# A mixture-of-experts slot list: positions found by repeated top-8 instead of by index search over running counts

## What was changed

The mask is written as 32-bit floats instead of bf16. PE transposes it into bank 6 (experts of the first 512 tokens on partitions 0 to 63, of the last 512 on 64 to 127) and sums, for partitions 64 to 127, how many of the first 512 tokens each expert has. DVE multiplies the transposed mask by a descending constant `desc`, so that earlier tokens have larger values, and appends 48 columns made from the sum for the later half. Six rounds of `max` (the eight largest) with `match_replace` by zero between them (five) pull out the 48 largest values in order. The two halves are put together on 64 partitions with a copy and two operations, and spread. The constants `tri`, `minus1` and three columns go; `desc` of 1024 columns comes. The reciprocal `wr1` stands after round 1 instead of round 2, and the start of `val1`'s tail is cleared on GpSimd ahead of time.

```diff
-        tri = const[:, K_TRI:K_MINUS].bitcast(BF16)
-        minus1 = const[:, K_MINUS:K_HALF].bitcast(BF16)
-        half_sign, half_least, half_base = (const[:, K_HALF + i:K_HALF + i + 1] for i in range(3))
+        desc = const[:, K_DESC:K_DESC + N]
...
-        mk1 = at(o + 3 * 512, NT * E1 // 2).bitcast(BF16).rearrange("p (t e) -> p t e", e=E1)
+        sc1, sb1, tm1, mk1, w1 = (at(o + i * 512, NT, E1) for i in range(5))
...
             g.memset(zrow, 0.0).then_inc(S("zeros_ready"), 1)
+            g.memset(val1[0:E1, CHUNK:CHUNK + CAP], 0.0).then_inc(S("zeros_ready"), 1)
...
-            dve.wait_ge(S("counts1_done"), 1)
-            step(v.tensor_copy(want1, bank[7][:, 0:CAP]))
-            dve.wait_ge(S("counts1_done"), 2)
+            dve.wait_ge(S("mT_done"), 1)
+            v.tensor_tensor(val1[:, 0:CHUNK], bank[6][:], desc[:, 0:CHUNK], ALU.mult)
+            dve.wait_ge(S("mT_done"), 2)
+            dve.wait_ge(S("zeros_ready"), 2)
+            step(v.tensor_tensor(val1[E1:P, CHUNK:CHUNK + CAP], bank[2][E1:P, 0:CAP], iota[E1:P, 0:CAP], ALU.subtract))
             for r in range(CAP // 8):
-                last = v.max_index(place1[:, 8 * r:8 * r + 8].bitcast(U32), want1[:, 8 * r:8 * r + 8],
-                                   last_two[:, 0:CHUNK + CAP])
-                if r == 2:
+                step(v.max(vhalf[:, 8 * r:8 * r + 8], val1))
+                if r < CAP // 8 - 1:
+                    step(v.match_replace(val1, vhalf[:, 8 * r:8 * r + 8], val1, 0.0))
+                if r == 1:
                     dve.wait_ge(S("ws1_ready"), 1)
                     step(v.reciprocal(wr1, ws1))
                     v.engine_nop().then_inc(S("wr1_ready"), 1)
-                    dve.wait_ge(S("counts1_done"), 3)
-                    v.tensor_scalar(here1, bank[2][:, 0:CAP], half_sign, half_least, ALU.mult, ALU.is_ge)
-            step(last)
-            step(v.scalar_tensor_tensor(here1, place1.bitcast(U32), half_base, here1, ALU.add, ALU.mult))
-            v.tensor_tensor(spreadv, here1.unsqueeze(1).to_broadcast([P, GE, CAP]), ingroup.unsqueeze(2).to_broadcast([P, GE, CAP]),
-                            ALU.mult).then_inc(S("spreadv_ready"), 1)
+            step(v.tensor_copy(vlate, vhalf[E1:P, :]))
+            step(v.scalar_tensor_tensor(vlate, vhalf[0:E1, :], 0.0, vlate, ALU.is_equal, ALU.mult))
+            step(v.scalar_tensor_tensor(v48, vlate, LATE, vhalf[0:E1, :], ALU.mult, ALU.add))
+            v.tensor_tensor(spreadv, v48.unsqueeze(1).to_broadcast([E1, GE, CAP]), ingroup.unsqueeze(2).to_broadcast([E1, GE, CAP]),
+                            ALU.mult).then_inc(S("v48_ready"), 1)
             dve.wait_ge(S("slotT_done"), 1)
             step(v.tensor_scalar(tokf.rearrange("p (g t) -> p t g", t=GT), bank[4][:, 0:ST].rearrange("p (t g) -> p t g", t=GT),
-                                 float(N), float(N), ALU.add, ALU.min))
+                                 -1.0, float(N), ALU.mult, ALU.add))
...
-            pe.wait_ge(S("shg_ready"), 2)
-            pe.wait_ge(S("ctok1_ready"), 3)
-            for bk in (bank[7], bank[2]):
-                mm(bk[:, 0:CAP], ident, iota[:, 1:1 + CAP], start=True, stop=False, skip_group_check=True)
             pe.wait_ge(S("mk1_ready"), 1)
             for i in range(NT // 2):
-                last = mm(bank[7][E1:P, 0:CAP], mk1[:, 2 * i, :], minus1, start=False, stop=(i == NT // 2 - 1), skip_group_check=True)
-            last.then_inc(S("counts1_done"), 1)
+                last = tr(bank[6][:, i * P:(i + 1) * P], mk1[:, 2 * i:2 * i + 2, :].rearrange("p h e -> p (h e)"), ident)
+            last.then_inc(S("mT_done"), 1)
+            pe.wait_ge(S("ctok1_ready"), 3)
             for i in range(NT // 2):
-                last = mm(bank[6][:, i * P:CHUNK], mk1[:, 2 * i:2 * i + 2, :].rearrange("p h e -> p (h e)"), tri[:, 0:CHUNK - i * P],
+                last = mm(bank[2][E1:P, 0:CAP], mk1[:, 2 * i, :], iota[:, 1:2].to_broadcast([P, CAP]),
                           start=(i == 0), stop=(i == NT // 2 - 1), skip_group_check=True)
-            last.then_inc(S("counts1_done"), 1)
-            for h in range(2):
-                for i in range(NT // 2):
-                    last = mm(bank[2][E1 * h:E1 * (h + 1), 0:CAP], mk1[:, 2 * i, :], minus1,
-                              start=False, stop=(i == NT // 2 - 1), skip_group_check=True)
-            last.then_inc(S("counts1_done"), 1)
-
-            pe.wait_ge(S("spreadv_ready"), 1)
+            last.then_inc(S("mT_done"), 1)
+
+            pe.wait_ge(S("v48_ready"), 1)
+            pe.wait_ge(S("shg_ready"), 1)
             for t in range(GT):
...
+    k[:, K_DESC:K_DESC + N] = (N - np.arange(N) - CHUNK * (p[:, None] >= E1)) / np.where(p[:, None] < E1, 1.0, LATE)
```

More of the change, by code:

```diff
@@ L59 @@
 LOW = -1e30
+LATE = 1024.0
 E2, R2, H2 = 8, 16, 704
@@ L71 @@
 E4_TOP = 2.0 ** 128 / 465.0
[L74 to L77, removed]
+K_ID, K_IOTA, K_DESC = 0, P, P + N
+K_CAUS = K_DESC + N
 K_TAB = K_CAUS + P
@@ L125, in build @@
         rows1 = sb("rows1", [P, RRING, 2, C], F32R)
-        bank = [ctx.enter_context(nc.psum_tensor(f"bank{i}", [P, CHUNK], F32)) for i in range(6)]
-        last_two = ctx.enter_context(nc.psum_tensor("bank67", [P, 2 * CHUNK], F32))
-        bank += [last_two[:, 0:CHUNK], last_two[:, CHUNK:2 * CHUNK]]
+        bank = [ctx.enter_context(nc.psum_tensor(f"bank{i}", [P, CHUNK], F32)) for i in range(8)]
         scratch = nc.dram_tensor("token_rows", [N + 1, ROW], F32, kind="Internal").ap()
@@ L142, in build @@
         emask = const[:, K_EM:K_EM + ST * E1].rearrange("p (t e) -> p t e", e=E1)
-        ingroup, ofgroup = const[:, K_PL:K_PL + GE], const[:, K_PL + GE:K_PL + 2 * GE]
+        ingroup, ofgroup = const[0:E1, K_PL:K_PL + GE], const[0:E1, K_PL + GE:K_PL + 2 * GE]
         def at(off, *dims, rows=P, buf=None):
@@ L185, in build @@
         xg = at(o, XRING, ROW)
-        sc1, sb1, tm1, w1 = (at(o + i * 512, NT, E1) for i in (0, 1, 2, 4))
-        mk1 = at(o + 3 * 512, NT * E1 // 2).bitcast(BF16).rearrange("p (t e) -> p t e", e=E1)
+        sc1, sb1, tm1, mk1, w1 = (at(o + i * 512, NT, E1) for i in range(5))
         hi4, lo4 = at(o + 2560, 64, 4), at(o + 2816, 64, 4)
@@ L193, in build @@
         shg = at(o, N, rows=F1)
-        spreadv = at(o + N, GE, CAP)
-        place1, here1, want1 = (at(o + N + GS + CAP * i, CAP) for i in range(3))
+        val1 = at(o + N, CHUNK + CAP); vlate = at(o + N + CHUNK + CAP, CAP, rows=E1)
+        spreadv = at(o + N + CHUNK + 2 * CAP, GE, CAP, rows=E1)
         wsel = at(o + N, GT, E1); o += 2 * N
@@ L206, in build @@
         ws1, wr1 = at(o, NT), at(o + 8, NT); o += 16
+        vhalf = at(o, CAP); v48 = at(o + CAP, CAP, rows=E1); o += 2 * CAP
         tokf, toki, wslot = at(o, ST), at(o + ST, ST), at(o + 2 * ST, ST); o += 3 * ST
+        m8d = at(o, 8, rows=E1); o += 8
         assert o <= AC, o
@@ L1889, in constants @@
     k[:, K_PL:K_PL + GE] = (p[:, None] % GE == np.arange(GE))
-    k[:, K_PL + GE:] = (p[:, None] % E1 // GE == np.arange(GE))
+    k[:, K_PL + GE:] = (p[:, None] // GE == np.arange(GE))
     return k
```

## The computation

```python
E, K, H, F = (64, 6, 256, 96)
CAP = 2 * (T * K // E)                      # 48
flat_e = topk_ids.reshape(-1)
order = jnp.argsort(flat_e)
se = flat_e[order]
pos = jnp.arange(Tn * K) - jnp.searchsorted(se, se, side='left')
tok = order // K
valid = pos < CAP
slot = jnp.where(valid, pos, CAP)
buf = jnp.zeros((E, CAP + 1, H), x.dtype).at[se, slot].set(x[tok])[:, :CAP]
h = silu(einsum('ech,ehf->ecf', buf, w_gate)) * einsum('ech,ehf->ecf', buf, w_up)
out = jnp.einsum('ecf,efh->ech', h, w_down)
gathered = out[se, jnp.minimum(pos, CAP - 1)] * valid
return segment_sum(gathered * w, tok, num_segments=Tn)
```

## Where the time went without the edit

| | |
|---|---|
| median of 3 runs | 456.5 us (454.85 to 459.44) |
| the profiled execution | 456.5 us, span 454.7 us |
| PE busy | 400.9 us (88%) |
| DVE busy | 360.4 us (79%) |
| ACT busy | 215.9 us (47%) |
| POOL busy | 108.5 us (24%) |
| mean granted TensorE clock | 0.968 |

### One profiled run, no edit

One profiled execution on the slowest core, in us unless ns is written; L12 is line 12 of the kernel. 1 busy time (PEld: TensorE's weight loads), 2 busy tenths in 40 slices (PEclk: granted clock), 3 DMA queues, 4 the chain that ended last, 5 costly groups with the idle time before them and its releaser, 6 DMA issues.

```text
span 454.7 us, 5110 instructions
## 1 busy us (share of the span) xinstructions
PE 400.9 (88%) x1680; PEld 216.3 (48%) x1680; DVE 360.4 (79%) x663; ACT 215.9 (47%) x398; POOL 108.5 (24%) x76
## 2 busy tenths in 40 slices
PE   0988999989988597998999999999999999998673
PEld 0433454677834255675677773444444344433220
DVE  4999969885989679897997879617986966449995
ACT  2864655563236645656774683521111141157780
POOL 1000004200000233343220000047684844540000
PEclk9999899989999599999999999999999999999897
DMA  7930000550039328775677530350000000000011
GB/s 278 396 155 1 2 0 0 210 196 0 1 129 322 104 64 222 209 237 159 214 232 241 215 116 1 138 233 0 1 0 0 0 0 1 1 0 0 1 48 46
DMA packets 12251, 47.45 MB, mean 104 GB/s; under 512 B 2897, under 2 KB 5434, under 8 KB 9794
## 3 DMA queue, kind: packets, MB, share of 16 engines
q1 hardware_dynamic: 11074, 43.20, 27.0%
q0 software_dynamic: 1152, 3.93, 3.8%
HBM read 44.76 MB, written 2.37 MB: 104 GB/s over the span
## 4 chain that ended last, share of the span: by engine, by line
PE 45%; DVE 29%; issue 14%; POOL 5%; DMA 4%; ACT 2%; POOLq 0%; DVEq 0%; SPq 0%
PE bank L1710 7%; PE bank L1697 6%; POOL arena L391 5%; PE bank L1574 4%; PE bank L1742 3%; PE bank L1739 3%; PE bank L1446 3%; DMA arena<-token_rows,arena 2%; PE bank L1355 2%; PE bank L1665 2%; PE bank L1490 2%; PE bank L1478 2%; PE bank L1629 1%; DMA vecs<-in_vecs 1%; DVE ekT L1319 1%
## 5 line engine op out<-in xcount | busy, mean ns | idle before, releaser
L676 ACT ACTIVATE early<-bank 128x512 f32<-128x512 f32 (+1 forms) x24 | 14.3, 597 | 86.0 <-PE bank L1710 76.6
L1574 PE MATMUL bank<-onehot,rows 128*128 128x512 f32 x192 | 52.4, 413 | 0.0
L1244 DVE TENSOR_TENSOR early<-early,bank 128x512 f32<-128x512 f32 (+1 forms) x24 | 16.4, 685 | 37.8 <-ACT early L676 34.3
L391 POOL DMA_INDIRECT arena<-token_rows,arena x24 | 30.6, 1275 | 54.4 <-PE bank L1612 48.5
L1710 PE MATMUL bank<-arena 128*128 128x512 f32 (+1 forms) x96 | 42.2, 600 | 0.1
L1574 PEld LDWEIGHTS bank<-onehot,rows 128*128 128x128 f32 x192 | 34.7, 193 | 10.3 <-issue 3.5
L1697 PE MATMUL bank<-cT,arena 128*128 128x512 f32 x80 | 37.9, 596 | 0.0
L402 POOL TENSOR_TENSOR early<-early,arena 128x512 f32<-128x512 f32 (+1 forms) x12 | 20.1, 1672 | 62.4 <-DMA arena<-pair_weights 55.6
L408 POOL TENSOR_TENSOR early<-early,arena 128x512 f32<-128x512 f32 x10 | 22.3, 2232 | 29.6 <-DVE early L1244 29.6
L1063 DVE TENSOR_SCALAR onehot<-const,arena 128x1024 fp32r<-128x1024 f32 x24 | 18.0, 754 | 10.7 <-PE bank L1574 10.3
L1710 PEld LDWEIGHTS bank<-arena 128*128 128x128 f32 (+1 forms) x96 | 15.7, 181 | 22.6 <-issue 21.2
(11 more groups left out here) (367 smaller groups left out, 858.9 us busy)
## 6 DMA issues: line engine op xcount, KB each, us to landing
arena<-in_w_gateup SPq DMA_DIRECT2D x16, 768.0 KB
arena<-in_w_down SPq DMA_DIRECT2D x8, 768.0 KB
arena<-in_wq SPq DMA_DIRECT2D x1, 2048.0 KB
arena<-in_wo SPq DMA_DIRECT2D x1, 2048.0 KB, 7.7
const<-in_const SPq DMA_DIRECT2D x1, 1688.0 KB, 10.7
arena<-in_w_upgate SPq DMA_DIRECT2D x1, 1408.0 KB, 5.8
kT<-in_kT SPq DMA_DIRECT2D x2, 512.0 KB, 4.9
xT<-in_xT SPq DMA_DIRECT2D x1, 1024.0 KB, 7.9
```

The source lines that it names most:

```text
L391: g.indirect_dma_start(xg[:, t % XRING, :], None, scratch[:, :], bass.IndirectOffsetOnAxis(ap=toki[:, t:t + 1].bitcast(U32), axis=0)).then ...
L1574: return mm(bank[2 * ct + ch][:], rows1[:, i % RRING, part, ct * P:(ct + 1) * P], onehot1[:, t, ch * CHUNK:(ch + 1) * CHUNK], start=False, ...
```

## Forecast, written ahead of the run

The prediction took one serial chain from mask through DVE search to gather as setting the time; 3.9 us for the search, 0.6 us in front and 0.3 us behind made 4.8 us more: 461.2 us, between 458.6 and 464.5.

## Measured

Change in run time: +1.4%.

The kernel after takes 463.35 us, median of 20 runs (459.04 to 467.25); before, on the same chips, 456.4 us (452.6 to 459.44). The ratio is 1.0136, with a 95% interval from 1.0111 to 1.016: slower, by 5.1 to 7.3 us, 6.2 us in the middle.

What follows compares the result with a forecast made beforehand.

Steps and rivals of the forecast that it cites:

- one serial chain through DVE, PE and GpSimd sets the time here: From mask to first gather: PE and GpSimd have nothing to do meanwhile, so a longer search moves everything behind it.
- each search would become a maximum and a replacement, serial: On DVE: six maxima and five replacements, each waiting for the last, 8.8 us with the reciprocal, 3.9 us more.
- In front: Before the maxima: product from a PSUM bank and small subtraction added, copy gone, transposes hidden; 0.6 us more.
- behind: After the maxima and replacements: two more small operations, 0.3 us more.
- the larger constants load under slack: The 380 KB of further constants load early, under slack; no time added.
- its clock was already low in this gap and rises again before the gathered rows arrive, so I add nothing: PE, waiting longer for the slot list: its clock recovers before the gathered rows arrive; nothing added.
- the way to the other side: Not slower: the expert loop takes back about 4 us, kernel stays at 457.0 us; within 1%: 0.41, faster: 0.03.

## Looking back

### Why the prediction of 461.2 us held in its range and fell short by over a microsecond

The main cause of the measured outcome, 6.2 us slower (ratio 1.0136, 1.0111 to 1.016), is the chain of maxima and replacements on DVE, which stands between the expert mask and the first gather and which no other work hides. That stretch grew from 9.54 us to 14.70 us, by 5.16 us. With the five replacements left out it fell to 10.51 us and the ratio to 1.0045. The kernel before, with seven more index searches in the same place and nothing else changed (5.28 us more in that stretch), came out at 1.0094 in one run and at 1.0111 in another, in which after, side by side with it, had 1.0129.

- That one serial chain through DVE, PE and GpSimd sets the time here: right. The extra time on DVE went through to the end; the kernel before with the added searches (the delayed kernel from here on) lost 4.3 to 5.1 us of its 5.3 us of delay in the median (1.0094 and 1.0111 times 455.5 us).
- That each search would become a maximum and a replacement, serial: right in kind, short in size. The prediction put 0.74 us to a maximum, 0.84 us to a replacement and 0.2 us to the reciprocal, 8.8 us in all. Measured start to start: 0.78 us (0.76 us and 0.02 us of issue), 0.83 us and 0.26 us, 9.1 us in all, 4.2 us over before instead of 3.9 us. The maximum itself took 745 ns, where scaling from 8 and 64 columns had given 660 ns, or 0.74 us with an allowance for its end: that scaling was from the spacing of operations that did not wait for one another. At 64 columns these start every 140 ns but last 209 ns each, and a chained operation shows its whole length.
- In front 0.6 us more was forecast and 0.59 us measured; behind, 0.3 us and 0.37 us. Together 4.8 us forecast, 5.16 us measured. (On the 456.5 us of before, 4.8 us gives 461.3 us, not 461.2 us; nothing hangs on it.)
- That the larger constants load under slack: right, as far as the time shows. Loaded into the kernel before and not used, they gave 0.998 (0.9949 to 1.0012).
- The step that failed is "its clock was already low in this gap and rises again before the gathered rows arrive, so I add nothing". In after PE began to turn the list at 157.57 us and the clock rose at 165.3 us, 7.8 us later; before, 5.9 us had passed. The gathered rows were there by 165.7 us, but PE was still at the products queued ahead of them, until 167.4 us, and the expert products began 9.44 us after the first gather, not 8.53 us. With eleven filler products keeping PE busy through the wait it was 7.87 us, and the ratio 1.0101 instead of 1.0129 to 1.0136. But the delayed kernel had 7.91 us in one execution and 9.20 us in another, as its clock rose after 4.7 us and after 7.3 us. So no fixed size can be given: over the 7.9 us that the gather allows, the stage took 0 to 1.5 us more, and as before itself had 0.6 us of this in its trace, a term from 0.6 us less to 0.9 us more should have stood in the sum and its range. The Trainium skill, in "TensorE: Matmul & The Clock Gate", section "What's actually happening", says of a kernel's start that the number of products at the lower clock is "run-variable" and depends on the phase of the gate. The 4.7 us and 7.3 us of one kernel show such a variation in the middle of a kernel.
- That the expert loop behind might take 4 us back, its weight loads being in flight sooner relative to it, was the way to the other side. In the traces some came back: first to eighth gate/up took 89.7 us in after, 91.9 us before. Most of it goes with the clock as well. In the second expert group PE of the kernel before fell to the lower clock level, and after stayed at the higher; here the rows of before and then those of after (timeline of PE: start us, us, engine, line):

```profile
179.31 1.02 PE L1566 MATMUL bank<-const,arena 128*128 128x128 f32 x6
179.98 1.20 PE L1574 MATMUL bank<-onehot,rows 128*128 128x512 f32 x2
180.98 0.63 PE L1612 MATMUL bank<-const,arena 128*96 128x128 f32 x2
181.26 2.06 PE L1574 MATMUL bank<-onehot,rows 128*128 128x512 f32 x4
```

```profile
184.00 0.82 PE L1559 MATMUL bank<-const,arena 128*128 128x128 f32 x6
184.58 0.72 PE L1567 MATMUL bank<-onehot,rows 128*128 128x512 f32 x2
185.14 0.38 PE L1605 MATMUL bank<-const,arena 128*96 128x128 f32 x2
185.28 1.17 PE L1567 MATMUL bank<-onehot,rows 128*128 128x512 f32 x4
```

From the first of these rows to the down products behind them (183.24 and 186.38 us) it took 3.9 us before and 2.4 us in after, 1.5 us of the 2.1 us. The delayed kernel, as late in both executions, had the fall in one (92.0 us) and not in the other (89.0 us), so it is neither a gift of the change nor of a late start alone.
- So the forecast owes part of its closeness to luck. It left out a loss of 0.9 us and a gain of 2.1 us, which in the traces of before and after work against each other, and the 4.8 us that it did count are near the 5.16 us of the chain. The other 1 us of the measured 6.2 us is open.

What stays open: 5.16 us of chain against 6.2 us measured. The interval begins at 5.1 us, so the chain may be all of it. The traces of after, which are of quicker executions, show 3.9 and 4.6 us more up to the last gate/up. The slower executions of after have a lower mean clock: of 55, the 18 at 0.963 to 0.965 had a median span of 458.7 us and the 17 at 0.955 or less one of 462.9 us. None of the latter was traced. In the 16 executions of the delayed kernel, and in the 45 of before beside it, the mean clock was never under 0.957; in the six of after beside it the lowest was 0.954. So the new form of the search may cost the clock something beyond its length. That is not shown: after had 1.0136 and 1.0129, the delayed kernel 1.0094 and 1.0111, with intervals that overlap, no run tested the 32-bit products apart from the rest, and why the clock is lower in these executions is not known.

### What to carry to other kernels

On a chain that nothing hides, count passes over the data, and whether each must wait for the one before: six index searches of 560 columns cost 4.9 us with the reciprocal, six maxima without replacements about the same, and it was the five replacements between them, 0.83 us each, that made the list 4.2 us later. Price an operation that waits by the whole duration of a lone one, not by the spacing of back-to-back ones. Where PE waits for such a chain, the work queued behind the wait runs at the lower clock for a time that differs from one execution to the next (4.7 to 7.8 us here, after waits of 11 us), so give it a range instead of zero.

### What the runs showed of the hardware

A maximum of 560 columns from SBUF took 745 ns, a replacement 725 ns and an index search out of PSUM 740 ns: nearly alike, 1.3 ns a column with all fixed time in it. The difference lies in what surrounds them. Index searches with nothing between them started every 0.72 us, the value load (70 ns) within the search before it; a replacement that had to wait had its load of 92 ns in front. The Trainium skill, in "Vector Engine (DVE) Microarchitecture Reference", section 3.9, says that the maximum does not use the match hardware, and that finding positions is a separate pass of a value load and a search. The traces agree: no value load stands before a maximum, and one of 70 to 92 ns stands before every search. Waiting for one's own last operation by a semaphore cost 0.02 us of issue. Unexpected was the clock: of two executions of one kernel, with the same wait of 11 us before, one had it back 4.7 us after PE took up work, the other 7.3 us.
